# Weight tiles of the expert stages: eight buffers instead of four, copied four tiles ahead instead of two

### What is the reference?

```python
# layer 0: E = 8, F = 512; layer 1: E = 14, F = 256; D = 128
topw, topi = jax.lax.top_k(probs, 2)
h = act(jnp.einsum('td,edf->tef', flat, w1) + b1)
y = jnp.einsum('tef,efd->ted', h, w2) + b2
out = jnp.einsum('te,ted->td', combine, y)      # only the two chosen experts count
```

### What was edited?

The weight tiles have eight buffers instead of four. ScalarE's and VectorE's copies, at the same place in their order, are for slot s+4 instead of s+2, and wait only for out(s-4), which was the last to read that buffer. GpSimd's copy in layer 0 stays three slots ahead, and waits for an up that lies four slots further back. Every reader takes its tile modulo eight.

```diff
-        self.tile = sb("tile", [P, 4, self.number + 1])
+        self.tile = sb("tile", [P, 8, self.number + 1])
...
 # TensorE, up and down
-                last = mm(W.s_ps[:, i, f * P:(f + 1) * P], X.tile[:, (k + 1) % 4, f * P:(f + 1) * P],
+                last = mm(W.s_ps[:, i, f * P:(f + 1) * P], X.tile[:, (k + 1) % 8, f * P:(f + 1) * P],
...
-                          X.tile[:, (k - 1) % 4, F + f * C:F + (f + 1) * C],
+                          X.tile[:, (k - 1) % 8, F + f * C:F + (f + 1) * C],
...
 # ScalarE
-        if is_slot(R, s + 2) and k % 2 == 1:
-            e = expert_of(act, R, s + 2)
-            if begun(c - 1):
-                act.wait_ge(X.out_ready, c - 1)
+        if is_slot(R, s + 4) and k % 2 == 1:
+            e = expert_of(act, R, s + 4)
+            if begun(c - 3):
+                act.wait_ge(X.out_ready, c - 3)
                 act.sem_inc(W.passed, 1)
             first = R.width if R.layer == 0 else 0
-            nc.scalar.activation(X.tile[:, (k + 2) % 4, first:], X.weights[:, bass.ds(e, 1), first:]
+            nc.scalar.activation(X.tile[:, (k + 4) % 8, first:], X.weights[:, bass.ds(e, 1), first:]
...
-    tile_sweep(act, R, body, 2)
+    tile_sweep(act, R, body, 4)
...
 # VectorE
-            if k % 2 == 0:
-                e = expert_of(dve, R, s + 2)
-                if begun(c - 1):
-                    dve.wait_ge(X.out_ready, c - 1)
-                v.tensor_copy(X.tile[:, (k + 2) % 4, :], X.weights[:, bass.ds(e, 1), :]
-                              .rearrange("p a f -> p (a f)")).then_inc(X.copied[0], 1)
+        if is_slot(R, s + 4) and k % 2 == 0:
+            e = expert_of(dve, R, s + 4)
+            if begun(c - 3):
+                dve.wait_ge(X.out_ready, c - 3)
+            v.tensor_copy(X.tile[:, (k + 4) % 8, :], X.weights[:, bass.ds(e, 1), :]
+                          .rearrange("p a f -> p (a f)")).then_inc(X.copied[0], 1)
...
-    tile_sweep(dve, R, body, 2)
+    tile_sweep(dve, R, body, 4)
...
 # GpSimd
-            if begun(c):
-                pool.wait_ge(X.up_full, c)
+            if begun(c - 4):
+                pool.wait_ge(X.up_full, c - 4)
                 pool.sem_inc(W.passed, 1)
-            nc.gpsimd.tensor_copy(X.tile[:, (k + 3) % 4, 0:R.width], X.weights[:, bass.ds(e, 1), 0:R.width]
+            nc.gpsimd.tensor_copy(X.tile[:, (k + 3) % 8, 0:R.width], X.weights[:, bass.ds(e, 1), 0:R.width]
```

More of the change, by code:

```diff
@@ L1390, in body @@
                 last = nc.scalar.activation(X.hidden[:, (k + 1) % 4, f * P:(f + 1) * P], W.s_ps[:, i, f * P:(f + 1) * P], func,
-                                            bias=X.tile[:, (k + 1) % 4, X.b1 + f:X.b1 + f + 1])
+                                            bias=X.tile[:, (k + 1) % 8, X.b1 + f:X.b1 + f + 1])
             last.then_inc(X.hidden_ready, 1)
-        if is_slot(R, s + 2) and k % 2 == 1:
-            e = expert_of(act, R, s + 2)
-            if begun(c - 1):
-                act.wait_ge(X.out_ready, c - 1)
+        if is_slot(R, s + 4) and k % 2 == 1:
+            e = expert_of(act, R, s + 4)
+            if begun(c - 3):
+                act.wait_ge(X.out_ready, c - 3)
                 act.sem_inc(W.passed, 1)
             first = R.width if R.layer == 0 else 0
-            nc.scalar.activation(X.tile[:, (k + 2) % 4, first:], X.weights[:, bass.ds(e, 1), first:]
+            nc.scalar.activation(X.tile[:, (k + 4) % 8, first:], X.weights[:, bass.ds(e, 1), first:]
                                  .rearrange("p a f -> p (a f)"), ACT.Copy).then_inc(X.copied[1], 1)
-    tile_sweep(act, R, body, 2)
+    tile_sweep(act, R, body, 4)
 def experts_vector(dve, nc, R, X, W):
@@ L1429, in body @@
                 dve.sem_inc(W.passed, 1)
-            v.scalar_tensor_tensor(X.ids[:, b:b + 1], X.rows[:, (k - 1) % 8, C + 1:C + 2], X.tile[:, b, X.number:],
+            v.scalar_tensor_tensor(X.ids[:, b:b + 1], X.rows[:, (k - 1) % 8, C + 1:C + 2], X.tile[:, (k - 1) % 8, X.number:],
                                    X.rows[:, (k - 1) % 8, C:C + 1], ALU.not_equal, ALU.add)
-            v.tensor_tensor(X.out[:, b, :], W.m_ps[:, (k - 1) % 2, 0:C], X.tile[:, b, X.b2:X.number],
+            v.tensor_tensor(X.out[:, b, :], W.m_ps[:, (k - 1) % 2, 0:C], X.tile[:, (k - 1) % 8, X.b2:X.number],
                             ALU.add).then_inc(X.out_ready, 1)
-    tile_sweep(dve, R, body, 2)
+    tile_sweep(dve, R, body, 4)
     body(R.slots, R.slots, 0)
```

### Where does the old version spend its time?

How to read it: one execution, slowest core, us unless ns; L and a number is a source line. 1 busy time by engine, 2 the same in 40 slices (tenths; PEclk the granted TensorE clock), 3 DMA queues, 4 the chain that set the end, 5 groups by cost and what they waited for, 6 DMA issues and landing times. The chain is left out here.

```text
span 2769.1 us, 62924 instructions
## 1 busy us (share of the span) xinstructions
PE 2078.1 (75%) x17788; PEld 1333.5 (48%) x17788; DVE 1774.0 (64%) x5291; ACT 1424.1 (51%) x3258; POOL 1056.1 (38%) x1213
## 2 busy tenths in 40 slices
PE   2799998998999839999449988888888882466600
PEld 1355554555555438888315554544444541455500
DVE  4777776777777424444477888777778763344466
ACT  0366565666666616666215656555555662355500
POOL 2113343434343465666421233333333225455511
PEclk9999999999999959999769999999999995799955
DMA  6232233223422032222342433343333303222244
GB/s 144 73 93 60 80 102 87 68 79 87 103 68 73 27 103 58 59 60 58 67 119 79 114 102 83 96 107 96 91 88 106 97 21 104 63 74 73 70 125 121
DMA packets 212521, 233.89 MB, mean 84 GB/s; under 512 B 30572, under 2 KB 191916, under 8 KB 204012
## 3 DMA queue, kind: packets, MB, share of 16 engines
q1 hardware_dynamic: 192236, 193.55, 26.8%
q0 software_dynamic: 17792, 36.76, 4.5%
q10 hardware_dynamic: 2240, 0.44, 0.1%
HBM read 127.98 MB, written 103.72 MB: 84 GB/s over the span
## 5 line engine op out<-in xcount | busy, mean ns | idle before, releaser
L493 DVE TENSOR_REDUCE neg_max<-m_ps 128x1 f32<-128x384 f32 (+3 forms) x1408 | 862.3, 638 | 339.6 <-PE m_ps L218 326.8
L377 ACT ACTIVATE probs<-s_ps 128x1024 f32<-128x1024 f32 (+3 forms) x1024 | 693.2, 702 | 436.3 <-PE s_ps L180 428.0
L218 PE MATMUL m_ps<-k_stack,q_stack 128*128 128x128 bf16 (+3 forms) x2048 | 515.9, 307 | 0.0
L180 PE MATMUL s_ps<-q_stack,k_stack 128*128 128x512 bf16 (+3 forms) x2048 | 508.1, 303 | 0.0
L213 PE MATMUL m_ps<-causal_sb,ident_sb 128*128 128x128 bf16 (+2 forms) x1408 | 354.9, 252 | 167.6 <-DVE neg_max L493 106.8
L178 PE MATMUL s_ps<-ident_sb,causal_sb 128*128 128x128 bf16 x2048 | 412.0, 222 | 31.2 <-ACT probs L377 19.4
L1456 POOL DMA_INDIRECT token_out<-x_out,x_ids x278 | 294.8, 1060 | 243.5 <-DVE x_out L1432 198.4
L196 PE MATMUL o_ps<-probs,v_aug 128*32 128x512 f32 (+3 forms) x4096 | 382.3, 445 | 0.0
L1390 ACT ACTIVATE x_hidden<-s_ps,x_tile 128x128 f32<-128x128 f32 x828 | 243.7, 366 | 198.8 <-PE s_ps L1357 188.9
L1357 PE MATMUL s_ps<-x_rows_t,x_tile 128*128 128x128 f32 x1656 | 246.5, 286 | 121.6 <-ACT x_tile L1399 94.3
L1196 POOL DMA_INDIRECT sorted_in<-route_rows,route_row x256 | 255.8, 999 | 196.7 <-DVE route_row L1041 113.8
(11 more groups left out here) (207 smaller groups left out, 2804.1 us busy)
## 6 DMA issues: line engine op xcount, KB each, us to landing
q_stack<-stack_dram SPq DMA_DIRECT2D x64, 512.0 KB
k_stack<-stack_dram SPq DMA_DIRECT2D x64, 512.0 KB
stack_dram<-part SPq DMA_DIRECT2D x64, 384.0 KB
x_rows<-sorted_in SPq DMA_DIRECT2D x278, 65.0 KB, 1.8
stack_dram<-part SPq DMA_DIRECT2D x64, 256.0 KB
stack_dram<-part SPq DMA_DIRECT2D x64, 128.0 KB
route_shared<-token_out SPq DMA_DIRECT2D x16, 512.0 KB, 4.1
last_got_sb<-token_out SPq DMA_DIRECT2D x16, 512.0 KB, 4.2
```

What stands on the lines that cost most here:

```text
L180: last = mm(bank[:, 0:T - kt * P], A.k_stack[:, cur, half, pair, kt * P:(kt + 1) * P], A.q_stack[:, cur, pair, kt * P:T], start=False, sto ...
L218: last = mm(bank[:, h - h0, :], A.q_stack[:, nxt, pair, qt * P:(qt + 1) * P], A.k_stack[:, nxt, half, pair, 0:keys], start=False, stop=(h ...
L377: do(A.probs[:, g % 4, :, 0:T - kt * P], W.s_ps[:, 2 * (g % 2):2 * (g % 2) + 2, 0:T - kt * P], ACT.Exp, scale=SCALE).then_inc(A.probs_read ...
L493: v.tensor_reduce(A.neg_max[:, ph, qt, h0:h0 + heads], W.m_ps[:, g % 2, 0:heads * (qt + 1) * P].rearrange("p (h k) -> p h k", h=heads), AX ...
```

### How fast was the old version?

| what | value |
|---|---|
| median of three runs | 2768.82 us (2768.59 to 2769.83) |
| profiled execution, its own time | 2770.92 us |
| span of the profile | 2769.1 us |
| busy: PE / PEld / DVE / ACT / POOL | 2078.1 / 1333.5 / 1774.0 / 1424.1 / 1056.1 us |
| copies to weight tiles, VectorE (L1422) | 139: 68 of 1157 elements a partition (layer 0), 71 of 643 (layer 1) |
| copies to weight tiles, ScalarE (L1399) | 139, 740 ns median |
| first and last "up" (L1357) start | 1038.9 and 2630.1 us |

### What did the forecast say?

The prediction took TensorE's wait for the next up's weight tile to bound both expert stages. Layer 1's 69 us and layer 0's 34 us sum to 103 us: 2769 - 103 = 2666 us, range 2640 to 2705.

### Faster or slower?

New time over old: 0.9683, so faster.

The changed kernel takes 2681.27 us (median of four runs, 2679.45 to 2682.18) where the kernel before took 2768.70: a ratio of 0.9683, 95% interval 0.9666 to 0.97. It is 87 us faster; the prediction said 103.

What follows compares the result with a forecast made beforehand.

Steps and rivals of the forecast that it cites:

- ScalarE's copy binds layer 1: Layer 1's expert stage: before the up TensorE idles 74.3 us in 200, 1.33 us a pair, all until ScalarE's copy.
- moving it opens the loop: Layer 1: up, function, copy, up form a loop at 3.57 us a pair; the copy two slots earlier removes it.
- a small loss: Layer 1: VectorE's copy, still standing in its order, was expected to cost little, within about 2.6 us a pair.
- VectorE's copy binds layer 0: Layer 0's expert stage: the up waits for VectorE's copy; 4.35 us a pair falls to 3.85, 34 us on 68 pairs.
- layer 1 would fall to 2.6 us a pair, held by GpSimd: Layer 1: GpSimd's scatters, 2.5 us a pair, become the next limit; 0.97 us gained on 71 pairs, 69 us.
- The forecast's 0.3 us between two scatters: Layer 1: GpSimd needs some 0.3 us of issue after each 0.96 us scatter when never short of work.
- nothing outside the two stages changes: Everything outside the two expert stages was to keep its time; the whole 103 us comes from the stages.
- The way to a slower kernel: Both stages: VectorE's copy keeps delaying the chain, denser work stretches GpSimd's scatters; 15 us lost, 2784 us; slower 0.03.

### Why was the prediction right in direction and in layer 0, and its gain in layer 1 too high?

**What the change did.** The kernel became 87 us faster (2681.27 us against 2768.70) because VectorE's and ScalarE's copies of an expert's weights, which TensorE's up multiplication (rows times w1) had to wait for, are now done two slots earlier. Layer 0's stage gained 35.7 us and layer 1's 48.3; layer 1 gained less than the 69 us forecast because there SyncE, which issues the loads of the rows, became the limit at 1.49 us a slot. With the eight buffers and the looser waits but the old lead of two slots the kernel took 2767.89 us, a ratio of 1.0006 (0.9997 to 1.0016) to the kernel before: the buffers alone do nothing, they only make the lead possible.

**That ScalarE's copy binds layer 1, and that moving it opens the loop: right about the wait, incomplete about what lies behind it.** Before the up TensorE idled 74.3 us in 200, all until that copy, in the kernel before, and 0.6 us in 150, none of it for the copy, in the changed one. But with ScalarE's copy alone moved the kernel took 2744.5 us, 20 us less than the kernel before beside it, and a pair of slots in layer 1 went only from 3.57 to 3.32 us, with 48.0 us in 150 now spent waiting for VectorE's copy. The prediction took VectorE's copy for a small loss once ScalarE's had moved; it is the second lock of the same door, and the change opened both.

**That VectorE's copy binds layer 0, with 0.5 us a pair to gain and 3.85 us left: right.** The pair went from 4.44 to 3.87 us, and the weight loads of the up idle 2.8 us in 160. With VectorE's copy alone moved the kernel took 2729.17 us, 36 us less, all of it in layer 0. GpSimd stayed below TensorE's pace, as was said: it still had 11.4 us in 160 of waiting for rows to scatter. The stretch of the stage became 35.7 us shorter, against a forecast of 34. The forecast read its pair, 4.35 us, from a single one; over 160 us it was 4.44.

**That layer 1 would fall to 2.6 us a pair, held by GpSimd: this is the step that failed.** It fell to 2.96. The term was 0.97 us on 71 pairs, 69 us; measured are 0.61 us a pair, 43 us, and 48.3 us from the stage's first load of rows to its last up. The limit is not GpSimd's scatter but SyncE, the engine that issues the loads of the rows. For each slot it loads the row's number from a table in SBUF (0.27 us), works on it (0.15 us and more), passes two waits and issues the DMA (0.33 us): 1.49 us a slot in the changed kernel, which is its pace. In the kernel before, SyncE had 35.1 us of waits in 200 us of layer 1, and in the changed one none in 150, while TensorE there waits for the rows of a slot before it can turn (transpose) them. Runs that give SyncE more and less to do bear it out:

| what SyncE does in layer 1 | us a pair | kernel, us |
|---|---|---|
| one more load from the table a slot | 4.23 | 2769.01 |
| as changed | 2.96 | 2681.27 |
| one load of two values in two slots | 2.76 | 2670.01 |
| two slots together: one load, one pair of waits | 2.59 | 2658.67 |

With SyncE relieved, the 2.6 us that had been forecast are there, and GpSimd is then scattering or between two scatters for 142.8 us of 150. So the floor that the prediction named is there, one limit further down, as far as the trace tells: no run changed GpSimd. The forecast's 0.3 us between two scatters does not stand in the row that it cites (22.1 us over 111 scatters), but it is the right size: with SyncE relieved it was 29.0 us in 95 such gaps. The search for the next limit weighed TensorE, VectorE and GpSimd and left out SyncE, whose instructions the page of the profile doesn't count as busy. The kernel before could have told: SyncE's 35.1 us of waits in 200 us on 112 slots leave it 1.47 us of its own instructions a slot, 2.94 us a pair, 0.02 from what was measured.

**That nothing outside the two stages changes: nearly.** The stretch from the first sum of the experts' rows to layer 1's first load of rows, all attention and routing, was 6.1 us shorter, 1000.8 us against 1006.9. No kernel tried changes a line of it; between the first and the last such sum in it, 781.1 to 787.6 us were seen in the traces of the two kernels and the six variants, the three longest in those whose layer 0 has the old pace. Part of it goes with TensorE's granted clock: what it lacked to full speed (one minus the granted clock), summed over this stretch, was 50.0 us in the kernel before and 49.7 and 50.1 in the other two long ones, 47.6 in the changed kernel and 43.3 to 46.3 in the other four. Whether the clock made them longer, and why it differed, was not tried and stays open.

**The way to a slower kernel**, that VectorE's copy goes on delaying the chain and denser work stretches GpSimd's scatters, did not come about. A scatter of layer 1 took 996 ns, 964 before, and in layer 0 1164 ns, 1177 before.

The Trainium skill, page "Perfetto Trace Analysis", section "What "DMA-bound" means", lists the issuing engine's sequencer as a way to be bound by DMA and describes it as a track of solid DMA slices. The trace agrees that the sequencer can be the limit, but not with the look of it: SyncE's DMA issues fill 0.33 of 1.49 us, the rest is the load from the table, register work and gaps. The Trainium skill, page "DMA: Bandwidth & Descriptors", section "Issuing engines are not separate DMA queues", says that the time to initiate a DMA is usually small beside the DMA itself. Here the issue by itself took 0.33 us, and a transfer of 65 KB landed 1.8 us after its issue in the kernel before, so that much agrees. But with all that leads up to it, above all the load of the row's number, it was 1.49 us a slot, and that is not small beside the transfer.

### What carries over to other kernels?

When a wait on a loop's critical path goes away, list what each engine needs for one round of the loop, the issuing engine too: elapsed time less its waits, not its busy share, since loads of a register from SBUF, register arithmetic and DMA issues count as idle in the page. Where two engines take turns at the same job, move both, as the second's wait shows only when the first's is gone. Extra buffers pay only through an earlier start; without the earlier start the eight buffers were worth nothing.

### What did the runs show of the hardware that was not expected?

- A value loaded from SBUF into a SyncE register for an address cost much more than the load: 0.27 us for the load itself, but 0.63 us a slot when one more was added, with the register instructions and gaps that go with it. Loading two neighbouring values in one instruction takes 0.47 us, so little is saved by that alone: 0.20 us a pair. Sharing the waits as well brought another 0.17 us a pair, at which point SyncE was no longer the limit.
- VectorE's copy of 643 elements a partition takes 0.50 us, but 0.46 to 0.64 us pass ahead of it in which VectorE waits for nothing. Its queue of instructions loads the expert's number from the table in that time (0.31 us median over 139 loads) and does the arithmetic for the address. With ScalarE's copy alone moved, TensorE waited 1.06 us a pair of layer 1 for this copy, about twice the copy's own duration.
